# Softmax shift from the first 58 of 64 tiles in a graph-attention layer, and column norms computed two groups later

### Which function is being tuned?

```python
h = jnp.maximum(_layernorm(x, axis=-1), 0.0)          # x: 8192 x 256, f32
H = h @ W_fc + b_fc                                    # 8192 x 256
s_src, s_dst = H @ w_att[:256], H @ w_att[256:]
scores = s_src[:, None] + s_dst[None, :] + b_att
scores = jnp.where(adj > 0, scores, -1e9)              # adj: 8192 x 8192, int32
out = x + jax.nn.softmax(scores, axis=1) @ H
```

### What does the change do?

The shift of the exponential is the maximum over the first 58 tiles instead of all 64. The last six tiles are reduced later; their negated maximum joins the minima in a third column, and a fifth check compares it with the shift. The exponentials and their scalings are cut at tile 58. These reductions, scalings and checks are put between the eight `low_part` steps ahead of the branch. The maximum is turned and spread over the partitions within the products of the last group, and the mean row is multiplied after the products of tiles 4 to 7. In the H stage the norm product and the steps that use its result come two groups later. PE's loop begins at group 8 instead of 6 and ACT's at group 12 instead of 8, with the groups before them written out.

```diff
@@ tensor
             times_w(5, 1, first=1)
+            turn(7, 1)
+            times_w(6, 0)
+            turn(8, 0)
+            times_w(7, 1)
             pe.wait_ge(w_sq_ready, 1)
...
                 mm = nc.tensor.matmul(side_acc[:, 0, 0:D], ones_n[:], w_sq[:, k], start=(k == 0), stop=(k == KH - 1))
             mm.then_inc(norms_psum, 1)
-            with pe.Fori(3, NG // 2 - 1) as w:
+            with pe.Fori(4, NG // 2 - 1) as w:
...
-            times_w(NG - 1, 1)
             pe.wait_ge(extremes_ready, 1)
-            nc.tensor.transpose(side_acc[0:1, 0, 0:P], extremes[:, 0:1], ident[:])
-            pe.wait_ge(extremes_ready, 2)
-            nc.tensor.transpose(side_acc[0:1, 0, P:2 * P], extremes[:, 1:2], ident[:]).then_inc(extremes_turned, 1)
+            nc.tensor.transpose(side_acc[0:1, 0, 0:P], extremes[:, 0:1], ident[:]).then_inc(extremes_turned, 1)
+            times_w(NG - 1, 1, end=1)
+            pe.wait_ge(units, 1)
+            pe.wait_ge(max_step, 1)
+            nc.tensor.matmul(max_all, one[0:1], max_row[:], start=True, stop=True).then_inc(max_all_ready, 1)
+            times_w(NG - 1, 1, first=1)
...
+            pe.wait_ge(masked, FIRST_ROWS * F)
+            pe.wait_ge(g_ready, NT - 2)
+            for t in range(HIGH_FIRST):
+                pe.wait_ge(hi_ready, t + 1)
+                for row in range(FIRST_ROWS - 1):
+                    high_product(row, row, t)
+            pe.wait_ge(g_ready, NT)
+            for t in range(HIGH_FIRST):
+                high_product(FIRST_ROWS - 1, FIRST_ROWS - 1, t)
             pe.wait_ge(least_ready, 2)
...
             mm.then_inc(least_turned_psum, 1)
...
             pe.wait_ge(es_ready, 4)
             for t in range(HIGH_FIRST):
                 pe.wait_ge(lo_dve, t + 1)
                 for row in range(FIRST_ROWS):
                     low_product(row, row, t)
+            pe.wait_ge(least_step, 2)
+            nc.tensor.matmul(least_all, one[:], least_diag[:], start=True, stop=True).then_inc(least_all_ready, 1)
             for t in range(HIGH_FIRST, SHIFT):
...
@@ scalar
-            act.wait_ge(g_ready, NT)
+            act.wait_ge(g_ready, MAX_TILES)
             act.wait_ge(neg_m_ready, 1)
             nc.scalar.activation(e[:, 0:SHIFT], g_ext[:, 0:SHIFT, D], ACT.Exp, bias=neg_m[:, 0:1]).then_inc(e_ready, 1)
-            nc.scalar.activation(e[:, SHIFT:NT], g_ext[:, SHIFT:NT, D], ACT.Exp, bias=neg_m[:, 0:1]).then_inc(e_ready, 1)
+            nc.scalar.activation(e[:, SHIFT:MAX_TILES], g_ext[:, SHIFT:MAX_TILES, D], ACT.Exp, bias=neg_m[:, 0:1]).then_inc(e_ready, 1)
+            stored_g(NG - 1, 0)
...
             act.wait_ge(es_ready, 1)
-            for n in range(SHIFT):
+            for n in range(2):
                 high_part(0, n)
-
-            act.wait_ge(es_ready, 2)
+            stored_g(NG - 1, 1)
+            for n in range(2, HIGH_FIRST):
+                high_part(0, n)
+            act.wait_ge(g_ready, NT)
+            nc.scalar.activation(e[:, MAX_TILES:NT], g_ext[:, MAX_TILES:NT, D], ACT.Exp, bias=neg_m[:, 0:1]).then_inc(e_ready, 1)
+            for n in range(HIGH_FIRST, SHIFT):
+                high_part(0, n)
+
+            act.wait_ge(es_ready, 5)
@@ vector
+            rise = checks[:, 4:5]
+            low_part(0)
+            dve.wait_ge(g_ready, NT)
+            nc.vector.tensor_reduce(extremes[:, 1:2], g_ext[:, MAX_TILES:NT, D], AX.X, ALU.max).then_inc(extremes_ready, 1)
+            nc.vector.tensor_reduce(least[:, 1, 0:2], g_ext[:, MAX_TILES:NT, D:NE].rearrange("p t c -> p c t"), AX.X, ALU.min)
+            dve.wait_ge(extremes_ready, 2)
+            nc.vector.tensor_scalar(least[:, 1, 2:3], extremes[:, 1:2], -1.0, None, ALU.mult).then_inc(least_ready, 1)
+            low_part(1)
+            dve.wait_ge(least_turned_psum, 1)
+            nc.vector.tensor_reduce(least_row[:], least_turned, AX.X, ALU.min).then_inc(least_step, 1)
+            low_part(2)
+            dve.wait_ge(least_step, 1)
+            nc.vector.tensor_scalar(least_diag[:], ident[0:3, 0:3], least_row[:, 0:1], None, ALU.mult).then_inc(least_step, 1)
+            low_part(3)
+            dve.wait_ge(e_ready, 3)
+            nc.vector.tensor_scalar(es[:, MAX_TILES:NT], e[:, MAX_TILES:NT], e_scale[:, 0:1], None, ALU.mult).then_inc(es_ready, 1)
+            nc.vector.tensor_scalar(e_high[:, MAX_TILES:NT], e[:, MAX_TILES:NT], TOP, None, ALU.mult).then_inc(es_ready, 1)
+            low_part(4)
+            dve.wait_ge(es_ready, 6)
+            nc.vector.scalar_tensor_tensor(e_low[:, MAX_TILES:NT], e[:, MAX_TILES:NT], TOP, e_high[:, MAX_TILES:NT], ALU.mult, ALU.subtract).then_inc(es_ready, 1)
             dve.wait_ge(least_all_ready, 1)
             dve.wait_ge(neg_m_ready, 1)
             nc.vector.tensor_scalar(spread, least_all[:, 0:1], neg_m[:, 0:1], -MAX_SPREAD, ALU.add, ALU.is_ge).then_inc(check_step, 1)
...
-            low_part(0)
-            dve.wait_ge(check_step, 4)
+            nc.vector.tensor_scalar(rise, least_all[:, 2:3], neg_m[:, 0:1], -MAX_RISE, ALU.subtract, ALU.is_ge).then_inc(check_step, 1)
+            low_part(5)
+            dve.wait_ge(check_step, 5)
             nc.vector.scalar_tensor_tensor(depth, least_all[:, 1:2], -MAX_DEPTH, depth, ALU.subtract, ALU.add).then_inc(check_step, 1)
-            low_part(1)
-            dve.wait_ge(check_step, 5)
+            low_part(6)
+            dve.wait_ge(check_step, 6)
             nc.vector.tensor_scalar(depth, depth, 0.0, None, ALU.is_ge).then_inc(check_step, 1)
-            low_part(2)
-            dve.wait_ge(check_step, 6)
+            low_part(7)
+            dve.wait_ge(check_step, 7)
             nc.vector.tensor_reduce(direct[:], checks[:], AX.X, ALU.min).then_inc(check_step, 1)
-            for t in range(3, UNROLL):
-                low_part(t)
```

More of the change, by code:

```diff
@@ L78 @@
 MAX_SPREAD = 6.0
+MAX_TILES = NT - 6
+MAX_RISE = 0.5
+FAR = 1e30
 MAX_DEPTH = 1e8
@@ L119, in build @@
         extremes = sb("extremes", [P, 2])
-        least = sb("least", [P, 2, 2])
+        least = sb("least", [P, 2, 3])
+        one = sb("one", [3, P])
         max_row = sb("max_row", [1, 1])
-        least_row = sb("least_row", [2, 1])
-        least_diag = sb("least_diag", [2, 2])
+        least_row = sb("least_row", [3, 1])
+        least_diag = sb("least_diag", [3, 3])
         shift_terms = sb("shift_terms", [P, 3])
         row_shift = sb("row_shift", [P, 1])
-        checks = sb("checks", [P, 4])
+        checks = sb("checks", [P, 5])
         direct = sb("direct", [P, 1], I32)
@@ L171, in build @@
         wa_turned_acc = acc[:, 2, 0:2 * KH]
-        one = ones_n[0:2]
         spare = side_acc[:, 1, 0:P]
-        least_turned, least_all = turn_acc[0:2, 0, 0:2 * P], g_acc[:, GT - 1, 0:2]
+        least_turned, least_all = g_acc[0:3, GT - 1, 0:2 * P], g_acc[:, GT - 1, 2 * P:2 * P + 3]
         weights_in = sem("weights_in")
@@ L275, in is_direct @@
         def is_direct(eng):
-            eng.wait_ge(check_step, 7)
+            eng.wait_ge(check_step, 8)
             return eng.value_load(direct[0:1, 0:1], min_val=0, max_val=1)
@@ L493, in _ @@
             pe.wait_ge(masked, FIRST_ROWS * F)
+            pe.wait_ge(g_ready, NT - 2)
             for t in range(HIGH_FIRST):
                 pe.wait_ge(hi_ready, t + 1)
-                for row in range(FIRST_ROWS):
+                for row in range(FIRST_ROWS - 1):
                     high_product(row, row, t)
+            pe.wait_ge(g_ready, NT)
+            for t in range(HIGH_FIRST):
+                high_product(FIRST_ROWS - 1, FIRST_ROWS - 1, t)
+            pe.wait_ge(least_ready, 2)
+            for late_tiles in range(2):
+                mm = nc.tensor.transpose(least_turned[:, late_tiles * P:(late_tiles + 1) * P], least[:, late_tiles], ident[:])
+            mm.then_inc(least_turned_psum, 1)
             pe.wait_ge(es_ready, 4)
@@ L508, in _ @@
             mm.then_inc(early_products, 1)
+            pe.wait_ge(mean_rows_ready, KH)
+            for h in range(KH):
+                mm = nc.tensor.matmul(side_acc[:, 1, 0:D], mean_rows[:, h], w_ext[:, h, 0:D], start=(h == 0), stop=(h == KH - 1))
+            mm.then_inc(g_mean_psum, 1)
             def direct_products():
+                pe.wait_ge(es_ready, 7)
                 for first, end in PIECES:
@@ L674, in _ @@
             group(7, 1)
+            group(8, 0)
+            group(9, 1)
             act.wait_ge(norm_max, 1)
             nc.scalar.activation(w_norm[:], w_norm_sq[:], ACT.Sqrt, scale=float(D * N)).then_inc(norm_root, 1)
-            with act.Fori(4, NG // 2 - 2) as w:
-                for k in range(2):
-                    group(2 * w + k, k)
+            group(10, 0)
+            group(11, 1)
             group(NG - 4, 0)
@@ L688, in _ @@
                 nc.scalar.activation(mean_rows[:, h], ones_n[:], ACT.Copy, scale=y_sum[:, h:h + 1]).then_inc(mean_rows_ready, 1)
-            stored_g(NG - 1, 0)
-            act.wait_ge(least_ready, 2)
-            stored_g(NG - 1, 1)
```

(43 more changed lines are left out.)

### What did one profiled run look like?

One profiled execution on the slowest core, in us unless ns is written; L12 is line 12 of the kernel. 1 busy time (PEld: TensorE's weight loads), 2 busy tenths in 40 slices (PEclk: granted clock), 3 DMA queues, 4 the chain that ended last, 5 costly groups with the idle time before them and its releaser, 6 DMA issues.

```text
span 987.1 us, 21586 instructions
## 1 busy us (share of the span) xinstructions
PE 979.7 (99%) x8630; PEld 871.5 (88%) x8630; DVE 527.6 (53%) x1169; ACT 88.6 (9%) x234; POOL 139.5 (14%) x262
## 2 busy tenths in 40 slices
PE   9999999999999999999999999999999999999998
PEld 8888888888888888888888888888888888888887
DVE  7877795455445544555455545554455445544511
ACT  6788500000000000000000000000000000000000
POOL 0320031111111111110111011101110111110000
PEclk9999999999999999999999999999999999999999
DMA  9999599998987897889878888888878878890000
GB/s 300 204 214 217 101 197 221 220 203 168 181 162 163 166 186 154 168 163 188 161 162 163 184 166 163 161 180 169 163 162 176 175 162 162 171 179 23 21 11 12
DMA packets 64495, 160.35 MB, mean 162 GB/s; under 512 B 6612, under 2 KB 31576, under 8 KB 64472
## 3 DMA queue, kind: packets, MB, share of 16 engines
q0 software_dynamic: 36864, 134.23, 70.3%
q1 hardware_dynamic: 27600, 25.83, 8.0%
q10 hardware_dynamic: 8, 0.00, 0.0%
HBM read 285.87 MB, written 8.39 MB: 298 GB/s over the span
## 4 chain that ended last, share of the span: by engine, by line
PE 99%; ACT 0%; issue 0%; DVE 0%; POOL 0%; DVEq 0%; POOLq 0%; ACTq 0%
PE low_acc L488 46%; PE acc L491 45%; PE acc L415 5%; PE low_acc L381 1%; PE low_acc L422 1%; PE low_acc L404 0%; PE low_acc L392 0%; PE low_acc L457 0%; ACT late L584 0%; PE acc L428 0%; PE acc L435 0%; ACT y_t L590 0%; ACT mask L659 0%; ACT g_mem L702 0%; DVE late L919 0%
## 5 line engine op out<-in xcount | busy, mean ns | idle before, releaser
L488 PE MATMUL low_acc<-g_mem,mask 128*128 128x258 f16 x4096 | 480.3, 273 | 0.0
L491 PE MATMUL acc<-g_mem,mask 128*128 128x256 f16 x4096 | 477.3, 273 | 0.3 <-ACT g_mem L702 0.3
L488 PEld LDWEIGHTS low_acc<-g_mem,mask 128*128 128x128 fp8e4 x4096 | 400.8, 98 | 49.9 <-DVE g_mem L895 0.3
L491 PEld LDWEIGHTS acc<-g_mem,mask 128*128 128x128 fp8e4 x4096 | 400.5, 98 | 47.1 <-ACT g_mem L702 0.3
L827 DVE TENSOR_SCALAR mask<-raw 128x2048 fp8e4<-128x2048 bf16 x256 | 296.6, 1220 | 1.9 <-DMA raw<-edges 1.9
L257 POOL DMA_DIRECT2D raw<-edges x256 | 138.8, 546 | 738.8 <-DVE mask L827 672.8
L919 DVE SCALAR_TENSOR_TENSOR late<-acc,rden,late 128x256 f32<-128x256 f32 x64 | 31.0, 484 | 313.7 <-PE acc L491 313.5
L903 DVE COPY e_sums<-low_acc 128x2 f32<-128x2 f32 x64 | 10.2, 159 | 113.7 <-PE low_acc L488 113.7
L415 PE MATMUL acc<-w_ext,y_t 128*128 128x258 f32 x256 | 59.4, 382 | 0.0
L415 PEld LDWEIGHTS acc<-w_ext,y_t 128*128 128x128 f32 x256 | 46.9, 190 | 7.0 <-ACT y_t L590 0.4
L914 DVE SCALAR_TENSOR_TENSOR late<-low_acc,rden,late 128x256 f32<-128x256 f32 x64 | 31.0, 484 | 2.2
(11 more groups left out here) (87 smaller groups left out, 129.8 us busy)
## 6 DMA issues: line engine op xcount, KB each, us to landing
raw<-edges POOLq DMA_DIRECT2D x256, 512.0 KB, 8.7
late<-x SPq DMA_DIRECT2D x64, 128.0 KB, 3.4
out<-late SPq DMA_DIRECT2D x64, 128.0 KB, 3.7
g_mem<-x SPq DMA_DIRECT2D x15, 512.0 KB, 8.7
g_mem<-x SPq DMA_DIRECT2D x2, 256.0 KB, 2.9
w_ext<-L_gnn_W_fc SPq DMA_DIRECT2D x1, 256.0 KB
wa_b<-L_gnn_w_att SPq DMA_DIRECT2D x1, 256.0 KB, 7.3
b_all<-L_gnn_b_fc SPq DMA_DIRECT2D x1, 128.0 KB, 7.4
```

Source lines behind the costliest of these rows:

```text
L488: return nc.tensor.matmul(low_acc[:, bank, 0:D + 2], mask[:, slot, t], low_e[:, t], start=(t == 0), stop=(t == NT - 1))
L491: return nc.tensor.matmul(acc[:, bank, 0:D], mask[:, slot, t], high[:, t], start=(t == 0), stop=(t == NT - 1))
```

### What were the times without the change?

| what | before |
|---|---|
| measured time, median of 3 runs | 988.65 us (988.57 to 989.17) |
| the profiled execution | 988.74 us, span 987.1 us |
| TensorE busy | 979.7 us, 99% |
| VectorE busy | 527.6 us, 53% |
| ScalarE busy | 88.6 us, 9% |
| chain that ended last | PE 99% |
| L488 and L491, products with the mask | 46% and 45% of the chain |
| L415, products with the weights | 5% of the chain |

### Did it help?

The kernel needs nearly the same time, 0.20% more.

The changed kernel takes 990.69 us (median of 21 runs, 989.74 to 993.91) against 988.89 us of the kernel before (21 runs beside them). The ratio is 1.0020, with a 95% interval of 1.0014 to 1.0026: 1.8 us more, and at least 1.4 us.

A forecast was written before the change was run, and what follows sets the result against it. TensorE was taken as the bound. The first piece behind the branch would start 4 us later, the H stage's 1 us included, so 988.65 + 4 gave about 992.5 us; predicted 992.4 us, range 989.6 to 994.0.

The forecast's parts named there:

- TensorE bounds the kernel and only its openings count: Whole kernel: a change counts only by when TensorE passes the H-stage wait, the maximum and the first piece behind the branch.
- The wait for the maximum closes, but nothing of it is kept: Between weight and mask products (82.17 to 85.25): most of these 3 us closes, but the branch takes the gain away.
- The flag and the branch: Behind eight low parts and late checks: flag near 91.3, TensorE's first piece near 94.8 instead of 90.78, 4 us later.
- The norms cost 1 us in the H stage: Group 7's turn still waits for VectorE, gaining about 0.2 us; norms cost 1.13 us later: about 1 us more.
- The way to the other side: VectorE without waits and a hidden branch keep the maximum's closed gap less the norms: about 987.3 us.

### Why the direction was right, and one of its terms had the wrong sign

**The main cause.** The change costs 1.8 us (990.69 against 988.89 us) as the difference of two parts. Moving the shift and the checks costs 2.8 us: with them alone, and the norms left in their old place, the kernel took 992.16 us against 989.41 us, 2.75 us more, and TensorE's first piece behind the branch came 2.78 us later. Moving the norms gives 1.5 us back in the traces. The largest single item of the 2.8 us is the flag of the branch, which now waits behind all eight low parts and the late checks. ScalarE can form no further upper half until the flag is read, and TensorE, which had work until 91.20 us, then waits 1.60 us. With the whole change but a flag made in the H stage from two early checks alone, and so ready long before, the first piece came 1.17 us earlier, and the kernel took 989.86 us against 989.41 us, 0.45 us more than before instead of 1.80. The other 1.64 us stay with the early flag too. By its trace they are waits of TensorE for the maximum and for halves that ScalarE and VectorE make one by one amid the last stores, the late reductions and the checks (1.78 us of idle time of TensorE, against 0.77 us with the norms moved alone), and 0.6 us more of busy time. No run takes these apart.

**TensorE bounds the kernel and only its openings count: right.** From the first piece behind the branch to the end of the span, the kernel before took 987.1 - 90.78 = 896.3 us and the changed one 989.0 - 92.78 = 896.2 us. All of the difference is made before that piece.

**The wait for the maximum closes, but nothing of it is kept: right, though the gap was worth less than its length.** The mask products began at 82.25 us instead of 85.25 us. They soon had to wait, for an upper half (0.71 us at 83.56), for low halves (0.24 and 0.19 us), and then for the branch. And of the 3.08 us of the gap before, TensorE was idle for 0.77 us only; for 2.31 us it worked, 1.13 us of that on the mean row, and this work came back later, the mean row at 90.17 us. The prediction counted the whole length as a gap.

**The flag and the branch: right, and nearly right in size.** The prediction gave the piece 3.0 us from this part, 4.0 us less the 1 us that it charged to the norms; the kernel with this part alone has 2.78 us. The prediction took 1.3 us from the flag to ScalarE's first part behind the branch; the changed kernel has 1.32 us (89.12 to 90.44). It took another 2.2 us to the piece; measured were 2.34 us (92.78 - 90.44). The prediction made this up of four upper halves and the last low part, but the chain shows one upper half of 0.52 us, four low parts in 1.69 us and 0.14 us of issue. The size agrees because the parts of both engines take about as long. That TensorE had nothing else to do meanwhile was wrong: it multiplied until 91.20 us, 2.08 us past the flag, and only the last 1.60 us were a wait. Before, ScalarE had been busy for most of the 1.30 us behind the flag and lost only 0.35 us by the branch. Now it stood idle for 4.75 us, most of it before the flag was ready. Of those 1.32 us the chain puts 0.64 us on the line that loads the flag into a register (0.47 and 0.17 us). The Trainium skill, in "Advanced Engine Details and Errata" under "Control Flow Timing", puts a compare-and-branch at about 108 ns. By that figure the jump is the small part of the cost, and the trace agrees: the step at the `If` took 0.05 us, with 0.03 us of issue on either side of it, and no single step behind the load of the flag is longer than 0.08 us.

**The norms cost 1 us in the H stage: wrong in sign.** The prediction took the VectorE row that ended at 39.14 us for the centring of group 7, and concluded that TensorE would have waited for it anyway. It was the centring of group 8: with the norms moved, TensorE turned group 7 at 37.59 us, while the row in question ran at 39.21. The centring of group 7 was the row before it, at 34.88. What held the turn up was the norm product itself, which stood ahead of it in TensorE's order and waited for ScalarE's squares of the weights. Counted from the turn of group 6, the turn of group 7 came at 3.49 us instead of 5.90 us (37.55 - 34.06 and 39.95 - 34.05), 2.4 us earlier. The norm product took 0.86 us of TensorE's chain later, and 1.5 us were left. The kernel with the norms moved alone has its first piece 1.53 us earlier; its time, 988.50 against 989.41 us, is lower by 0.91 us, but the ratio of 0.9996 has an interval of 0.9987 to 1.0005, which still holds no change at all. It does exclude 1 us more.

**The sum.** The prediction added +1.0 and +3.0 to 4.0 us; with 988.65 us that makes 992.65 us, of which it made "about 992.5" and then 992.4 us. The traces show -1.53 and +2.78, together 1.25 us, and 1.28 us in the whole kernel. The runs say 1.8 us (1.4 to 2.6 by the interval). The half microsecond between the traces and the runs is not explained. In the two profiled executions the spans differ by 1.9 us, and what exceeds the 1.28 us lies ahead of the turn of group 6 (34.06 against 33.34 us), in a start that varied by 0.8 us in three traces of the unchanged kernel. The range of 989.6 to 994.0 us holds the measured time because it was wide on that side, with a term of 2.5 us wrong in it. That the time fell into it is in part luck; that it rose is not, as the larger term was right.

**The way to the other side** was that VectorE gets through without waits and the branch is hidden. With the flag ready long before, the branch hid on ScalarE, but VectorE still held TensorE up for 0.43 us, by its own branch (0.69 us) and the work of the late checks. Even then the kernel was not faster than before: its ratio was 1.0007 (0.9998 to 1.0016). The 987.3 us that the prediction gave this way took most of the 3 us of the gap as a gain, and no more than 0.77 us of it was idle time.

**What stays open.** Taking the three low parts from between the checks moved the flag and the piece by the same 0.80 us in the trace, as the cost of the flag wants. But the measured time (990.93 against 989.41 us) can't show so small a step. Also open is how the 1.64 us that the early flag leaves divide among the late reductions, the checks and the moved work of TensorE.

### What carries over to other kernels?

When an engine's instructions are interleaved to hide waits, look for the one result among them that another engine's branch reads: the low parts filled the waits between the checks, and in return each of them stood ahead of the flag. Count how much of a gap on the bounding engine is idle time before you price it: of the 3.08 us here it was 0.77 us, and the rest was work that only moved. Even the idle part is worth nothing if the producers behind it are stopped a few microseconds later, so follow the chain to the next point at which that engine has to wait. And before a row is used as the bound of a wait, make sure which group it belongs to: on an engine that works ahead, the row that stands beside the wait is often that of the next one.

### What did the runs show of the hardware?

A branch on a flag costs about 1.3 us on ScalarE from the end of the write of the flag to the start of the next instruction: 1.30, 1.30, 1.29, 1.31, 1.29, 1.32 and 1.32 us in the seven traces in which it waits for the flag. It hardly gets cheaper when the flag has long been ready: with the early flag, ScalarE's first instruction behind the branch began 1.26 us after the last thing that it had to wait for (86.42 to 87.68). VectorE went on 0.69 us after its last check there (89.04 to 89.73), though the load of the flag, ready long before, had begun beside that check at 88.63 and ended at 89.18. And the unchanged kernel began its H stage at 33.34, 34.16 and 34.05 us in three executions, a spread of 0.8 us, while the 57.4 us behind that point agreed within 0.01 us.
